# Another cyclic order of the steps on all engines of a gated delta-rule and expert kernel, with four places for expert weights

## The chip, the cores and the metric

The kernel runs on all 8 cores of one Trainium2 chip. The time is device microseconds of the slowest core, the median of several runs. Each core computes 128 rows of the output (a quarter of one of two sequences) and shares nothing with the others.

## The reference, cut to what matters

```python
xn = layernorm(x)                                   # x: (2, 512, 256), float32
q, k, v = (silu(short_conv(xn @ W, conv_w)) for ...) # 16 heads of 128, 4 taps
g = -exp(A_log) * softplus(xn @ Wfa @ Wfb + dt_bias)
beta = sigmoid(xn @ Wb)
q, k = l2norm(q) * D ** -0.5, l2norm(k)
def step(S, (qt, kt, vt, gt, bt)):                  # over the 512 positions
    S = S * exp(gt)[..., :, None]
    u = (vt - kt @ S) * bt
    S = S + outer(kt, u)
    return S, qt @ S
s = (rmsnorm(o, w) * sigmoid(xn @ Wga @ Wgb)) @ Wo
# 64 experts of width 64, top 8 by router, softmax weights W, and a shared expert
inter = silu(gate) * up * W
f = einsum(inter, dp_w) + sigmoid(xn @ sh_gate1) * shared(xn)
out = x + s * silu(f)
```

## The kernel before

A core holds up to 512 positions (4 chunks of 128, `NC`) and needs outputs for the last 128 (`TAIL`). The scan is done in chunks. For each head the decayed products of keys with keys and queries are built in seven levels of doubling block size: `level(u, l)` on TensorE (PE) writes to a bank `LV`, and VectorE (`queries`) and GpSimd (`keys`, `total`) scale the operands for the next level. The triangular inverse is built beside it: `inv_w(u, l)` (PE), `copy_w` (ScalarE), `inv_t(u, l)` (PE), `inverse` and `turn_t` (VectorE). Levels 0 to 4 are products of 32-column or 32x32 tiles of the array, level 5 is too, level 6 is of 64 rows or columns. Then a chain over the chunks, full-array products of 128 columns: `old` (PE), `right` (VectorE), `solve` (PE), `copy_u` (ScalarE), `grow` (PE), `state` (VectorE). `read_out`, the normalised output, `turn_o` and `out_project` end a head. `project_z/k/v/q` make the inputs of a head (up to 512 columns, full array) with convolution taps on ScalarE (first tap, `tap_k`...) and VectorE (`conv_*`, three more). ScalarE's functions need four table loads a cycle.

The 64 experts are dealt over the 16 heads: two pairs a head (`PPU`), a "unit" of gate and up products (`expert_gate_up`, 8 rows of 128 columns on PE each), `expert_silu` (ScalarE), `expert_hidden` (VectorE), `expert_weigh` (GpSimd), and `expert_down` (PE).

Each engine runs one written order of calls inside `for i in range(HEADS + 8)`; `run(step, i - n, ...)` issues a step of head `i - n` if there is such a head. So all heads go through one cycle of steps, several heads at once, and within an engine nothing is reordered. `after(engine, step, u)` waits for a step of head u by a semaphore. On PE, `run_or_idle` issues a product of zeros into the accumulator (L647) for heads that no longer exist, as long as `i < LAST_IDLE` (22). Both projections' and experts' weights have two places each, refilled by SyncE's queue: `refill(load_..., i - n)` waits for the step of head u - 2 that frees the place.

Lines of the profile: L372 `project_z`, L378 `project_k`, L386 `project_v`, L395 and L396 `project_q`, L444 and L448 levels 0 to 4, L437 level 5, L430 level 6, L405 `norms`, L476 / L471 / L466 `inv_w` 1 to 4 / 5 / 6, L500 / L495 / L490 `inv_t` likewise, L510 `inv_x`, L536 `old`, L547 `solve`, L557 `grow`, L565 and L566 `read_out`, L582 gate/up, L590 down, L570 `turn_o`, L575 `out_project`. ScalarE: L1074 table loads, L1117 `tap_v`, L1122 `tap_q`, L1138 `silu_v`, L1157 copy_w5, L1152 copy_w6, L1164 other copy_w, L1205 `copy_u`, L1237 `copy_o`.

Of the kernel before, what the change touches and what calls it, by code (L numbers as in the profile page):

```python
# [14 lines left out]
P = 128  # L15
BATCH, SEQ, HID = 2, 512, 256
HEADS, D = 16, 128
# [14 lines left out]
LAST_IDLE = HEADS + 6  # L32
# [14 lines left out]
assert TAIL == CH == P and PPU * HEADS == PAIRS  # L47


def build(nc, x_in, wproj, wout, wab, wrouter, wshared, wsh_down, wgu, wdown, consts_in, masks, route_dram, out):  # L50
    with ExitStack() as ctx:
# [36 lines left out]
        gu = sb("gu", P, 2, PPU, KT, 2, P)  # L88
        dw = sb("dw", P, 2, PPU, HID)
# [32 lines left out]
        sg = ring("sg", 2, PPU * TAIL)  # L122
# [88 lines left out]
        d_wbc = [sem(f"d_wbc{i}") for i in range(2)]  # L211
        d_wp, d_gu, d_dw, d_wo = [[sem(f"{n}{i}") for i in range(2)] for n in ("d_wp", "d_gu", "d_dw", "d_wo")]
# [3 lines left out]
        def loaded(eng, slots, u):  # L216
            eng.wait_ge(slots[u % 2], 16 * (u // 2 + 1))
# [83 lines left out]
        def _(sp):  # L301
# [11 lines left out]
            def load_gate_up(u):  # L313
                after(sp, "expert_up", u - 2)
                after(sp, "expert_gate", u - 2)
                sp.dma_start(gu[:, u % 2, :, :, :, :].rearrange("p a k g c -> p (a k g c)"),
                             wgu[u * P:(u + 1) * P, :]).then_inc(d_gu[u % 2], 16)

            def load_down(u):
                after(sp, "expert_down", u - 2)  # L320
                sp.dma_start(dw[:, u % 2, :, :].rearrange("p a h -> p (a h)"),
                             wdown[u * P:(u + 1) * P, :]).then_inc(d_dw[u % 2], 16)

            def load_route(u):
                after(sp, "expert_weigh", u - 2)
                rows = route_dram.rearrange("(n e) t -> e n t", e=2)
                for e in range(2):
                    sp.dma_start(wbc[e * INNER:(e + 1) * INNER, PPU * u:PPU * (u + 1), :],
                                 rows[e:e + 1, PPU * u:PPU * (u + 1), :].to_broadcast([INNER, PPU, TAIL]))                        .then_inc(d_wbc[u % 2], 16)
# [23 lines left out]
            for i in range(2, HEADS + 8):  # L353
# [10 lines left out]
        def _(pe):  # L364
            mm = pe.matmul

            def project_z(u):

                loaded(pe, d_wp, u)
                after(pe, "copy_k", u - 2)  # L370
                after(pe, "expert_hidden", u - 1)
                mm(FB[0][:, :], weight(u, 6), fa[:, :], start=True, stop=True).then_inc(done["project_z"], 1)  # L372
# [204 lines left out]
            def expert_gate_up(u, g):  # L577
                loaded(pe, d_gu, u)
                after(pe, "plus_z", u)
                for a in range(PPU):  # L580
                    for k in range(KT):
                        m = mm(FB[0][:, (g * PPU + a) * TAIL:(g * PPU + a + 1) * TAIL], gu[:, u % 2, a, k, g, :],  # L582
# [3 lines left out]
            def expert_down(u):  # L586
                loaded(pe, d_dw, u)
                after(pe, "expert_weigh", u)
                for a in range(PPU):
                    m = mm(acc_f, sg(u)[:, a * TAIL:(a + 1) * TAIL], dw[:, u % 2, a, :], start=False,  # L590
                           stop=False)
# [61 lines left out]
            for i in range(HEADS + 8):  # L653

                run(grow, i - 6, 2)
                run(turn_k, i - 5)
                run(level, i - 4, 0)
                if i == 4:
                    finish_prologue()
                run(norms, i - 4)  # L660
                run(inv_w, i - 5, 5)
                run(old, i - 6, 3)
                run_or_idle(expert_down, i - 5)
                run_or_idle(project_k, i - 3, 0)
                run(solve, i - 6, 3)
                run(inv_t, i - 5, 5)
                run(inv_x, i - 5)
                run(read_out, i - 6)
                run(level, i - 4, 1)
                run(inv_w, i - 5, 6)  # L670
                run(out_project, i - 7)
                run_or_idle(project_z, i - 3)
                run(level, i - 4, 2)
                run(inv_t, i - 5, 6)
                run(turn_o, i - 6)
                run(turn_v, i - 4)
                run_or_idle(project_k, i - 3, 1)
                run(solve, i - 5, 0)
                if i == 4:
                    clear_inverse()  # L680
                run(inv_w, i - 4, 1)
                run(level, i - 4, 3)
                run(inv_t, i - 4, 1)
                run(grow, i - 5, 0)
                run_or_idle(project_q, i - 3)
                run(old, i - 5, 1)
                run_or_idle(expert_gate_up, i - 3, 1)
                run(solve, i - 5, 1)
                run(inv_w, i - 4, 2)
                run(level, i - 4, 4)  # L690
                run(inv_t, i - 4, 2)
                run(grow, i - 5, 1)
                run_or_idle(project_v, i - 2, 0)
                run(inv_w, i - 4, 3)
                run(level, i - 4, 5)
                run(inv_t, i - 4, 3)
                run(old, i - 5, 2)
                run_or_idle(expert_gate_up, i - 3, 0)
                run(solve, i - 5, 2)
                run(inv_w, i - 4, 4)  # L700
                run(level, i - 4, 6)
                run(inv_t, i - 4, 4)
                run_or_idle(project_v, i - 2, 1)

        @block.vector
        def _(ve):
# [276 lines left out]
            for i in range(HEADS + 8):  # L983
                run(turn_t, i - 2, 0)
                run(keep_p, i - 2, 2)
                run(queries, i - 2, 3)
                run(queries, i - 2, 4)
                run(keep_p, i - 2, 3)
                run(state, i - 3, 0)
                run(inverse, i - 2, 1)  # L990
                run(right, i - 3, 1)
                run(turn_t, i - 2, 1)
                run(conv_q, i - 1, 1)
                run(conv_q, i - 1, 2)
                run(keep_b, i - 2, 3)
                run(conv_q, i - 1, 3)
                run(conv_k, i - 1, 1)
                run(keep_p, i - 2, 4)
                run(inverse, i - 2, 2)
                run(turn_t, i - 2, 2)  # L1000
                run(queries, i - 2, 5)
                run(conv_k, i - 1, 2)
                run(state, i - 3, 1)
                run(conv_k, i - 1, 3)
                if i == 1:
                    shared_hidden()
                run(inverse, i - 2, 3)
                run(keep_b, i - 2, 4)
                run(right, i - 3, 2)
                run(turn_t, i - 2, 3)  # L1010
                run(queries, i - 2, 6)
                run(keep_p, i - 2, 5)
                run(decay, i - 1)
                run(expert_hidden, i - 1)
# [449 lines left out]
```

## Time and profile before

| | us |
|---|---|
| median of 3 runs (lowest, highest) | 442.24 (441.73, 445.54) |
| the profiled execution, its own time | 444.94 |
| its span on the slowest core (all cores 430.9 to 443.1) | 443.1 |
| TensorE busy | 399.6 (90%) |
| VectorE busy | 317.7 (72%) |
| ScalarE busy | 297.8 (67%) |
| GpSimd busy | 139.9 (32%) |
| mean granted TensorE clock, cores 0 to 3 / 4 to 7 (median) | 0.975 / 0.978 |

Busy shares are means over the whole span, start and end included, so they understate the middle. TensorE's products overlap, and the ends that the profile gives are modelled: the price of a piece of TensorE work is read from its start to the start of the next piece, not from its duration. In a timeline an idle time in brackets is the one just before the row, with what ended it; "issue" means that nothing that the profile shows was waited for. The profile is of the slowest core, core 3.

### The profile page before, as it was taken

The numbers are of one execution on the slowest core, as the hardware profiler recorded it, in microseconds if no ns is written. First come the engines' busy times: TensorE is split into PE (matmuls) and PEld (weight loads), VectorE is DVE, ScalarE is ACT, GpSimd is POOL, SyncE is SP. The second block draws the span as 40 slices with busy tenths as digits, with TensorE's granted clock in tenths as the row PEclk, the third lists the DMA queues.
The fourth block names the chain that finished last, engine by engine and source line by source line (L and its number), as shares of the span: only waits on it lengthen the run. The fifth ranks groups of instructions, "written<-read, shape, count | busy, mean of one in ns | idle before, by whom it ended". The sixth has DMA issues, their size and how long they took to land.

```text
span 443.1 us, 24100 instructions; the slowest of 8 cores (430.9 to 443.1 us)
## 1 busy us (share of the span) xinstructions
PE 399.6 (90%) x9929; PEld 301.7 (68%) x9929; DVE 317.7 (72%) x1097; ACT 297.8 (67%) x676; POOL 139.9 (32%) x267
## 2 busy tenths in 40 slices
PE   0959899889989899999999999999999999998984
PEld 0535467658777677777777777777777778786753
DVE  3251587868868588878787888878887888885432
ACT  3274495867858496969787777868786878782312
POOL 2001243423333143434333433334333343334000
PEclk9995799998989899999999999999999999999699
DMA  5700204040502204030304040404040212000000
GB/s 150 236 0 5 74 16 123 16 120 16 131 16 61 80 17 134 17 134 18 134 16 135 16 134 16 134 17 134 16 123 23 85 64 84 15 4 17 3 13 13
DMA packets 15100, 28.35 MB, mean 64 GB/s; under 512 B 1680, under 2 KB 8592, under 8 KB 14992
## 3 DMA queue, kind: packets, MB, share of 16 engines
q1 hardware_dynamic: 14992, 26.81, 20.4%
q8 instruction: 80, 1.31, 1.2%
q14 instruction: 28, 0.23, 0.2%
HBM read 26.64 MB, written 0.16 MB: 60 GB/s over the span
## 4 chain that ended last, share of the span: by engine, by line
PE 81%; issue 7%; ACT 6%; DVE 4%; DMA 1%; DVEq 0%; ACTq 0%
PE LV L444 6%; PE FB L582 6%; PE FB L378 6%; PE IA L500 6%; PE IA L476 5%; PE FB L386 5%; PE CHB L536 4%; PE CHB L547 4%; PE CHB L557 3%; PE ACC L590 3%; PE LV L430 3%; PE FB L372 3%; PE ACC L647 3%; PE ACC L575 2%; PE IA L466 2%
## 5 line engine op out<-in xcount | busy, mean ns | idle before, releaser
L1341 POOL TENSOR_TENSOR kq<-kq,tot 128x256 f32<-128x256 f32 x96 | 65.8, 686 | 225.0 <-PE LV L444 166.5
L1074 ACT ACT_TABLE_LOAD x68 | 87.2, 1283 | 2.0 <-PEq L1456 0.7
L789 DVE TENSOR_TENSOR KpQ<-KpQ,tot 128x320 f32<-128x320 f32 x96 | 51.0, 531 | 25.3 <-PE LV L444 25.3
L1205 ACT ACTIVATE U<-CHB,scal 128x128 f32<-128x128 f32 x64 | 23.4, 365 | 40.5 <-PE CHB L547 40.5
L444 PEld LDWEIGHTS LV<-KpQ,kq 128*32 128x32 f32 x2560 | 29.1, 112 | 26.8 <-issue 18.4
L444 PE MATMUL LV<-KpQ,kq 128*32 128x16 f32 (+1 forms) x2560 | 37.9, 189 | 6.2 <-DVE KpQ L741 3.5
L722 DVE SCALAR_TENSOR_TENSOR act_v<-FB,wpc,act_v 128x511 f32<-128x511 f32 (+2 forms) x48 | 35.7, 743 | 8.4 <-ACT act_v L1117 8.1
L476 PEld LDWEIGHTS IA<-Tr,Bs 32*32 32x32 f32 x2048 | 23.6, 109 | 25.6 <-issue 20.0
L500 PE MATMUL IA<-TP,Ws 32*32 32x16 f32 x2048 | 30.8, 181 | 7.3 <-issue 5.5
L476 PE MATMUL IA<-Tr,Bs 32*32 32x16 f32 x2048 | 30.8, 182 | 6.0 <-issue 5.8
L582 PE MATMUL FB<-xT,gu 128*128 128x128 f32 x256 | 36.0, 286 | 0.0
L714 DVE SCALAR_TENSOR_TENSOR kq<-FB,wpc,kq 128x511 f32<-128x511 f32 (+2 forms) x48 | 35.4, 737 | 0.1
L386 PE MATMUL FB<-xT,wpc 128*128 128x512 f32 x64 | 34.3, 620 | 1.1 <-ACT gate L1090 1.1
L1326 POOL TENSOR_TENSOR tot<-tot 128x160 f32<-128x160 f32 (+2 forms) x96 | 34.7, 362 | 0.0
L378 PE MATMUL FB<-xT,wpc 128*128 128x512 f32 x64 | 34.4, 620 | 0.0
L500 PEld LDWEIGHTS IA<-TP,Ws 32*32 32x32 f32 x2048 | 23.5, 107 | 15.4 <-issue 9.4
L582 PEld LDWEIGHTS FB<-xT,gu 128*128 128x128 f32 x256 | 33.4, 203 | 0.5 <-issue 0.5
L1164 ACT ACTIVATE Ws<-IA 128x64 f32<-128x64 f32 x64 | 14.1, 221 | 23.9 <-PE IA L476 23.4
L890 DVE SCALAR_TENSOR_TENSOR R<-vT,scal,CHB 128x128 f32<-128x128 f32 x48 | 16.7, 347 | 16.1 <-PE CHB L536 15.6
L536 PE MATMUL CHB<-S,KpQ 128*128 128x128 f32 x96 | 23.1, 324 | 1.3 <-issue 0.9
L557 PE MATMUL CHB<-U,ksT 128*128 128x128 f32 x96 | 22.6, 316 | 1.0 <-ACT U L1205 0.9
L1182 ACT ACTIVATE Tf<-TP 32x160 f32<-32x160 f32 x64 | 21.2, 331 | 2.2 <-DVE TP L866 1.7
(177 smaller groups left out, 914.7 us busy)
## 6 DMA issues: line engine op xcount, KB each, us to landing
wpc<-wproj SPq DMA_DIRECT2D x16, 518.0 KB, 5.6
gu<-wgu SPq DMA_DIRECT2D x16, 512.0 KB, 5.0
dw<-wdown SPq DMA_DIRECT2D x16, 256.0 KB, 2.9
wo<-wout SPq DMA_DIRECT2D x16, 128.0 KB, 3.8
wbc<-route_rows SPq DMA_DIRECT2D x32, 64.0 KB, 2.7
xw<-x SPq DMA_DIRECT2D x1, 512.0 KB, 4.3
pro<-wab SPq DMA_DIRECT2D x1, 256.0 KB, 3.2
mask<-masks SPq DMA_DIRECT2D x1, 224.0 KB, 6.3
```

The lines of the kernel that those rows point to most:

```text
L378: mm(FB[1][:, :], weight(u, 2 + k), xT[:, k, :], start=k == 0, stop=k == KT - 1)\
L386: mm(FB[2][:, :], weight(u, 4 + k), xT[:, k, :], start=k == 0, stop=k == KT - 1)\
L444: m = mm(packed(bank[block_of(b), at:at + n * HT], n, s), k[:, c, b, :], seconds(q[:, c:c + n, b, :], s), start=True, stop=True)
L476: m = mm(split(bank_w[own, c * HT:(c + 1) * HT], s), Bs[own, l, c, :], first(Tr[own, c, :], s), start=True, stop=True)
L500: m = mm(split(bank_t[own, c * HT:(c + 1) * HT], s), Ws[own, c, :], second(TP(u)[own, c, :], s), start=True, stop=True)
L536: mm(ch_r, chunk(KpQ(u), c), S(2 * u + c % 2), start=True, stop=True).then_inc(done[f"old{c}"], 1)
L557: mm(ch_s, chunk(ksT(u), c), U(2 * u + c % 2), start=True, stop=True).then_inc(done[f"grow{c}"], 1)
L582: m = mm(FB[0][:, (g * PPU + a) * TAIL:(g * PPU + a + 1) * TAIL], gu[:, u % 2, a, k, g, :], xT[:, k, T0:SEQ], start=k == 0, stop=k == KT - 1)
L722: stt(act_v(u)[:, j:SEQ], FB[2][:, 0:SEQ - j], tap_of(u, 2, TAPS - 1 - j), act_v(u)[:, j:SEQ], ALU.mult, ALU.add).then_inc(done[f"conv_v{j ...
L789: tt(q, q, by.to_broadcast([P, (EXT - lo) // (2 * s), s]), ALU.mult).then_inc(done[f"queries{l}"], 1)
L1074: ac.preload_act_table_set(name)
L1341: tt(k, k, by.to_broadcast([P, hi // (2 * s), s]), ALU.mult).then_inc(done[f"keys{l}"], 1)
```

## The change

Every engine gets another order of calls. The head offsets differ (PE's now go from `i` to `i - 4` and not from `i - 2` to `i - 7`), but the stages that share a turn are much the same. `EXPERT_PLACES` names for each unit a turn and a slot; all 16 units are in slot 0, so `unit(i, 1)` is -1 always and the calls for slot 1 issue nothing. `UNITS = 4` gives gate/up weights, down weights and the hidden activations `sg` four places for two. Some waits are added on PE. `LAST_IDLE` becomes `HEADS + 3`, with the loop running to `HEADS + 13`. Beyond that every step's own instructions are the same.

```diff
-LAST_IDLE = HEADS + 6
+LAST_IDLE = HEADS + 3
+UNITS = 4
+EXPERT_PLACES = [(0, 0), (1, 0), (2, 0), (3, 0), (4, 0), (5, 0), (6, 0), (7, 0), (8, 0), (9, 0), (10, 0), (11,
+                 0), (12, 0), (13, 0), (14, 0), (15, 0)]
+def unit(i, slot):
+
+    return EXPERT_PLACES.index((i, slot)) if (i, slot) in EXPERT_PLACES else -1
...
-        gu = sb("gu", P, 2, PPU, KT, 2, P)
-        dw = sb("dw", P, 2, PPU, HID)
+        gu = sb("gu", P, UNITS, PPU, KT, 2, P)
+        dw = sb("dw", P, UNITS, PPU, HID)
...
-        sg = ring("sg", 2, PPU * TAIL)
+        sg = ring("sg", UNITS, PPU * TAIL)
...
-                refill(load_out, i - 8)
-                refill(load_route, i - 5)
-                refill(load_down, i - 5)
-                refill(load_gate_up, i - 5)
+            for i in range(2, HEADS + 13):
+                refill(load_route, unit(i - 6, 0))
+                refill(load_down, unit(i - 6, 0))
                 refill(load_projections, i - 4)
...
+                refill(load_out, i - 6)
+                refill(load_gate_up, unit(i - 5, 1))
+                refill(load_gate_up, unit(i - 4, 0))
...
             def project_z(u):
                 loaded(pe, d_wp, u)
+                after(pe, "plus_z", u - 1)
                 after(pe, "copy_k", u - 2)
-                after(pe, "expert_hidden", u - 1)
+                after(pe, "expert_hidden", last_unit(u - 1, 1))
...
             def turn_k(u):
                 after(pe, f"keys{LEV}", u)
-                after(pe, "expert_hidden", u + 1)
+                after(pe, "plus_z", u + 1)
+                after(pe, "expert_hidden", last_unit(u + 1, 0))
...
             def expert_gate_up(u, g):
+                i, slot = EXPERT_PLACES[u]
                 loaded(pe, d_gu, u)
-                after(pe, "plus_z", u)
+                after(pe, "plus_z", i)
+                after(pe, "copy_k", i - 2 + slot)
+                after(pe, "expert_hidden", u - 1)
```

The order on PE, as added (a line that names slot 1 issues nothing):

```diff
+    run(inv_t, i - 3, 4)
+    run(level, i - 2, 0)
+    if i == 2:
         finish_prologue()
+    run(norms, i - 2)
+    run(old, i - 4, 3)
+    run(turn_k, i - 3)
+    run_or_idle(expert_down, unit(i - 3, 0))
+    run_or_idle(project_k, i - 1, 0)
+    run(solve, i - 4, 3)
+    run(inv_w, i - 3, 5)
+    run(level, i - 2, 1)
+    run(inv_t, i - 3, 5)
+    run(inv_x, i - 3)
+    run(read_out, i - 4)
+    run_or_idle(project_z, i - 1)
+    run(inv_w, i - 3, 6)
+    run(level, i - 2, 2)
+    run(inv_t, i - 3, 6)
+    run(turn_v, i - 2)
+    run_or_idle(project_k, i - 1, 1)
+    run(turn_o, i - 4)
+    if i == 2:
         clear_inverse()
+    run(inv_w, i - 2, 1)
+    run(level, i - 2, 3)
+    run(inv_t, i - 2, 1)
+    run(solve, i - 3, 0)
+    run_or_idle(project_q, i - 1)
+    run(grow, i - 3, 0)
+    run_or_idle(expert_down, unit(i - 3, 1))
+    run(inv_w, i - 2, 2)
+    run(level, i - 2, 4)
+    run(inv_t, i - 2, 2)
+    run(old, i - 3, 1)
+    run_or_idle(expert_gate_up, unit(i - 1, 0), 1)
+    run_or_idle(project_v, i, 0)
+    run(solve, i - 3, 1)
+    run(inv_w, i - 2, 3)
+    run(level, i - 2, 5)
+    run(inv_t, i - 2, 3)
+    run(grow, i - 3, 1)
+    run(out_project, i - 4)
+    run_or_idle(expert_gate_up, unit(i - 1, 0), 0)
+    run_or_idle(expert_gate_up, unit(i - 1, 1), 0)
+    run(old, i - 3, 2)
+    run(level, i - 2, 6)
+    run_or_idle(expert_gate_up, unit(i - 1, 1), 1)
+    run(inv_w, i - 2, 4)
+    run(solve, i - 3, 2)
+    run_or_idle(project_v, i, 1)
+    run(grow, i - 3, 2)
```

On ScalarE and VectorE:

```diff
+    run(exp_e, i - 4)
+    run(copy_u, i - 6, 1)
+    run(copy_w, i - 5, 3)
+    run(silu_kq, i - 4)
+    run(square, i - 4)
+    if i == 4:
         finish_prologue()
+    run(expert_silu, unit(i - 4, 0))
+    run(copy_w, i - 5, 4)
+    run(copy_u, i - 6, 2)
+    run(tap_v, i - 3)
+    run(silu_v, i - 4)
+    run(gate_exp, i - 6)
+    run(quads, i - 5)
+    run(copy_k, i - 5)
+    run(log_n, i - 4)
+    run(copy_w, i - 5, 5)
+    run(copy_u, i - 6, 3)
+    run(half_n, i - 4)
+    run(copy_x, i - 5)
+    run(out_square, i - 6)
+    run(out_log, i - 6)
+    run(out_rms, i - 6)
+    run(copy_w, i - 5, 6)
+    run(plus_z, i - 3)
+    run(copy_v, i - 4)
+    run(copy_w, i - 4, 1)
+    run(copy_o, i - 6)
+    run(copy_u, i - 5, 0)
+    run(expert_silu, unit(i - 4, 1))
+    run(tap_q, i - 3)
+    run(copy_w, i - 4, 2)
+    run(tap_k, i - 3)
+    run(gate_plus, i - 3)
...
+    run(out_variance, i - 5)
+    run(conv_v, i - 2, 3)
+    run(other_half, i - 3)
+    run(keep_b, i - 3, 1)
+    run(inverse, i - 3, 0)
+    run(len_n, i - 3)
+    run(out_miss, i - 5)
+    run(out_correct, i - 5)
+    run(turn_t, i - 3, 0)
+    run(out_factor, i - 5)
+    run(out_scale, i - 5)
+    run(inverse, i - 4, 6)
+    run(keep_p, i - 3, 1)
+    run(keep_p, i - 3, 2)
+    run(queries, i - 3, 3)
+    run(keep_b, i - 3, 2)
+    run(inverse, i - 3, 1)
+    run(turn_t, i - 3, 1)
+    run(queries, i - 3, 4)
+    run(keep_b, i - 3, 3)
+    run(state, i - 4, 0)
+    run(conv_q, i - 2, 1)
+    run(conv_q, i - 2, 2)
+    run(conv_q, i - 2, 3)
+    run(inverse, i - 3, 2)
+    run(conv_k, i - 2, 1)
+    run(right, i - 4, 1)
+    run(turn_t, i - 3, 2)
+    run(queries, i - 3, 5)
+    run(keep_p, i - 3, 3)
+    run(conv_k, i - 2, 2)
+    run(keep_p, i - 3, 4)
+    run(conv_k, i - 2, 3)
+    if i == 2:
         shared_hidden()
+    run(keep_b, i - 3, 4)
+    run(queries, i - 3, 6)
+    run(state, i - 4, 1)
+    run(keep_b, i - 3, 5)
+    run(inverse, i - 3, 3)
+    run(turn_t, i - 3, 3)
+    run(right, i - 4, 2)
+    run(decay, i - 2)
+    run(queries, i - 3, 7)
+    run(keep_p, i - 3, 5)
+    run(keep_b, i - 3, 6)
+    run(keep_p, i - 3, 6)
+    run(state, i - 4, 2)
+    run(expert_hidden, unit(i - 2, 0))
+    run(inverse, i - 3, 4)
+    run(queries, i - 2, 1)
+    run(right, i - 4, 3)
+    run(turn_t, i - 3, 4)
+    run(diag, i - 2)
+    run(eps_n, i - 2)
+    run(recip_n, i - 2)
+    run(conv_v, i - 1, 1)
+    run(scale_n, i - 2)
+    run(expert_hidden, unit(i - 2, 1))
+    run(eps_q, i - 2)
+    run(conv_v, i - 1, 2)
+    run(queries, i - 2, 2)
+    run(inverse, i - 3, 5)
+    run(inv_half, i - 2)
+    run(keep_p, i - 2, 0)
+    if i == 2:
         shared_gated()
+    run(keep_b, i - 2, 0)
```

On GpSimd `keys` of one head now run in turn with `total` of the next.

## Rows read from the trace of the kernel before

**Rows 1.** The page: its first line and busy time, share, instructions of TensorE.
```profile
span 443.1 us, 24100 instructions; the slowest of 8 cores (430.9 to 443.1 us)
...
PE 399.6 (90%) x9929; PEld 301.7 (68%) x9929; DVE 317.7 (72%) x1097; ACT 297.8 (67%) x676; POOL 139.9 (32%) x267
```

**Rows 2.** Stretches of one cycle: length, busy PE, PEld, DVE, ACT, POOL, clock, DMA.
```profile
197.23:220.38 23.15, 22.32 (x617) 17.29 (x615) 19.11 (x68) 17.91 (x42) 8.71 (x17) 1.00 0.20 72
...
359.37:381.71 22.34, 22.03 (x616) 17.02 (x615) 19.13 (x67) 17.93 (x42) 8.35 (x17) 1.00 0.17 51
```

**Rows 3.** Timeline of TensorE in one cycle: start, duration, engine, line, operation.
```profile
360.04 0.39 PE L536 MATMUL CHB<-S,KpQ 128*128 128x128 f32 x2
360.26 1.06 PE L582 MATMUL FB<-xT,gu 128*128 128x128 f32 x8
...
362.63 0.49 PE L557 MATMUL CHB<-U,ksT 128*128 128x128 f32 x2
...
363.91 0.44 PE L476 MATMUL IA<-Tr,Bs 32*32 32x16 f32 x32
364.28 0.49 PE L437 MATMUL LV<-KpQ,kq 128*32 128x32 f32 x16
364.87 0.31 PE L500 MATMUL IA<-TP,Ws 32*32 32x16 f32 x15
...
370.23 0.46 PE L444 MATMUL LV<-KpQ,kq 128*32 128x16 f32 x32
...
373.80 0.34 PE L495 MATMUL IA<-TP,W 32*32 32x32 f32 x10
...
374.97 0.46 PE L444 MATMUL LV<-KpQ,kq 128*32 128x16 f32 x32
375.36 0.68 PE L466 MATMUL IA<-T,B 64*64 64x64 f32 x8
375.96 0.70 PE L575 MATMUL ACC<-wo,oscT 128*128 128x256 f32 x2
...
379.04 1.02 PE L378 MATMUL FB<-xT,wpc 128*128 128x512 f32 x2
379.90 0.38 PE L547 MATMUL CHB<-vT,Tf 128*128 128x128 f32 x2
380.22 0.44 PE L476 MATMUL IA<-Tr,Bs 32*32 32x16 f32 x32
```

**Rows 4.** Timeline of ScalarE in the same cycle.
```profile
360.24 0.37 ACT L1122 ACTIVATE kq<-FB,wpc 128x128 f32<-128x128 f32 x1 [0.79 <-PE FB L396]
...
364.61 0.20 ACT L1164 ACTIVATE Ws<-IA 128x64 f32<-128x64 f32 x1
...
368.44 0.62 ACT L1138 ACTIVATE act_v<-act_v 128x512 f32<-128x512 f32 x1
...
371.97 0.28 ACT L1157 ACTIVATE W<-IA 128x128 f32<-128x128 f32 x1
...
372.38 0.67 ACT L1117 ACTIVATE act_v<-FB,wpc 128x512 f32<-128x512 f32 x1
...
376.18 0.38 ACT L1152 ACTIVATE W<-IA 64x256 f32<-64x256 f32 x1
...
380.74 0.23 ACT L1164 ACTIVATE Ws<-IA 128x64 f32<-128x64 f32 x1 [0.65 <-PE IA L476]
```

**Rows 5.** Timeline of TensorE, a stall within `inv_t3` in an earlier cycle.
```profile
203.67 0.44 PE L500 MATMUL IA<-TP,Ws 32*32 32x16 f32 x31 [0.74 <-issue]
```

**Rows 6.** Timeline of the end, TensorE and ScalarE.
```profile
435.85 2.76 PE L647 MATMUL ACC<-xT,zeros 128*128 128x256 f32 x12
436.06 0.37 ACT L1237 ACTIVATE oscT<-CHB,const_sb 128x128 f32<-128x128 f32 x1 [1.44 <-PE CHB L570]
...
438.45 0.59 PE L575 MATMUL ACC<-wo,oscT 128*128 128x256 f32 x2
```

**Rows 7.** Timeline of TensorE at the start: `level2` of head 0.
```profile
47.51 0.46 PE L444 MATMUL LV<-KpQ,kq 128*32 128x16 f32 x32 [1.82 <-DVE KpQ L789]
```

More of the change, by code:

```diff
@@ L46, with last_unit @@
 NORM_AT = LV5_AT + NX * TILE
-assert TAIL == CH == P and PPU * HEADS == PAIRS
+UNITS = 4
+EXPERT_PLACES = [(0, 0), (1, 0), (2, 0), (3, 0), (4, 0), (5, 0), (6, 0), (7, 0), (8, 0), (9, 0), (10, 0), (11,
+                 0), (12, 0), (13, 0), (14, 0), (15, 0)]
+assert TAIL == CH == P and PPU * HEADS == PAIRS == PPU * len(EXPERT_PLACES)
+def unit(i, slot):
+    return EXPERT_PLACES.index((i, slot)) if (i, slot) in EXPERT_PLACES else -1
+def last_unit(i, slot):
+    return sum(place <= (i, slot) for place in EXPERT_PLACES) - 1
 def build(nc, x_in, wproj, wout, wab, wrouter, wshared, wsh_down, wgu, wdown, consts_in, masks, route_dram, out):
@@ L649, in _ @@
             pe.wait_ge(pro_a, PA_GA)
[L653 to L658, printed above, removed]
-                    finish_prologue()
[L660 to L679, printed above, removed]
-                    clear_inverse()
[L681 to L703, printed above, removed]
@@ L1143, in expert_silu @@
                 after(ac, "expert_up", u)
-                after(ac, "expert_down", u - 2)
+                after(ac, "expert_down", u - UNITS)
                 A(sg(u), FB[0][:, 0:PPU * TAIL], ACT.Silu).then_inc(done["expert_silu"], 1)
@@ L1269, in finish_prologue @@
                 A(route_t, CHB[0:EXPERTS, P:P + TAIL], ACT.Copy).then_inc(pro_a, 1)
-            for i in range(HEADS + 8):
-                run(copy_u, i - 4, 2)
-                run(copy_w, i - 3, 4)
-                run(square, i - 2)
-                if i == 2:
-                    finish_prologue()
-                run(silu_v, i - 2)
-                run(gate_exp, i - 3)
-                run(quads, i - 3)
-                run(copy_w, i - 3, 5)
-                run(log_n, i - 2)
-                run(tap_v, i - 1)
-                run(copy_k, i - 3)
-                run(copy_u, i - 4, 3)
-                run(half_n, i - 2)
-                run(copy_x, i - 3)
-                run(out_square, i - 4)
-                run(out_log, i - 4)
-                run(out_rms, i - 4)
-                run(copy_w, i - 3, 6)
-                run(plus_z, i - 1)
-                run(copy_o, i - 4)
-                run(copy_v, i - 2)
-                run(copy_w, i - 2, 1)
-                run(copy_u, i - 3, 0)
-                run(tap_k, i - 1)
-                run(tap_q, i - 1)
-                run(copy_u, i - 3, 1)
-                run(copy_w, i - 2, 2)
-                run(gate_plus, i - 1)
-                run(exp_e, i - 1)
-                run(copy_w, i - 2, 3)
-                run(silu_kq, i - 1)
-                run(expert_silu, i - 1)
```

139 lines of the change are left out of this document (40 added, 99 removed).

## The prediction

> **What bounds the kernel now.** I read the page's busy shares first, then the busy time by stretches cut at one step of the cycle, then one cycle of the PE timeline beside ScalarE's, and the two ends. TensorE (PE) is busy 399.6 of 443.1 us [rows 1]. Cut from one `project_q` to the next, a cycle (one head's worth of every step) lasts 23.15 us in the middle and 22.34 us near the end; PE is busy 22.32 and 22.03 us of these, VectorE (DVE) 19.11 and 19.13, ScalarE (ACT) 17.91 and 17.93 [rows 2]. So PE's queue sets the pace, and a cycle is the sum of PE's pieces from start to start plus what it is made to wait. Some fifteen such full cycles carry the time: whatever the new order adds to one counts 15 times, whatever it changes at an end counts once.
>
> The starts of PE's pieces give their prices [rows 3]. A 512-column projection with full-array pieces on both sides takes 379.90 - 379.04 = 0.86 us; the one-product steps of the state chain (`old`, `solve`, `grow`) take 0.22 us with a full piece behind (360.04 to 360.26), and 0.32 us where a tiled piece follows (379.90 to 380.22). A 256-column out projection entered from a tiled piece takes 0.54 us (375.96 to the next start; two 128-column products of 0.22 and a boundary of 0.10). So each passage between tiled and full-array pieces costs about **0.10 us**. One `level` takes 0.39 us (374.97 to 375.36), an `inv_w` of four tiles 0.37 (363.91 to 364.28), the 64-row `inv_w6` 0.60 (375.36 to 375.96).
>
> Pieces alone make 22.0 us. The 1.1 us beside it in a 23.15 us cycle is mostly one stall that no other engine ends, 0.74 us of "issue" in the middle of `inv_t3` [rows 5], with some loss around it.
>
> **The change, part by part.**
>
> *Fewer passages.* In the old cycle full-array pieces stand in eight runs: v1-grow2-turn_k; old3-down-k0-solve3; read_out; out-z; turn_o-turn_v-k1-solve0; grow0-q-old1-gate/up-solve1; grow1-v0; old2-gate/up-solve2. In the new one there are seven: old3-turn_k-down-k0-solve3; read_out-z; turn_v-k1-turn_o; solve0-q-grow0; old1-gate/up-v0-solve1; grow1-out-gate/up-old2; solve2-v1-grow2. One run less is two passages less: 2 x 0.10 = 0.2 us a cycle, **-3.0 us** over 15. Passages from one tiled shape to another I count at nothing: `level1` ahead of the 64-row `inv_w6` goes by in 0.39 us, no longer than tiled work of its size elsewhere. The Trainium skill (TensorEngine Tiling (Array Packing), Key Properties) says that any change of tiling mode drains TensorE. By that rule the changes between tiled shapes would count too; there are 27 changes of shape in the old cycle and 26 in the new, and this term would be half, -1.5 us. Despite the change's title no unit is placed in slot 1, so the calls with slot 1 issue nothing, and the expert products are in the same runs as other full pieces.
>
> *Three ScalarE copies get less cover.* PE asks for the copy of each tile product two pieces later.
> (a) `inv_w6`, `level2`, `inv_t6` now stand together; before, the out projection and the z projection lay between. ACT started its copy of `inv_w1` 0.52 us after that group's start (380.22 to 380.74), 0.08 us after its last modelled end (0.44) [rows 3, 4]. The 64-row group lasts 0.68, its copy 0.38, and PE goes on 0.06 us after a copy (364.61 + 0.20 to 364.87). That is 0.68 + 0.08 + 0.38 + 0.06 = 1.20 us, against 0.60 + 0.39 = 0.99 us that PE needs to get to `inv_t6`: **0.21 us** of wait.
> (b) `inv_w5`, `level1`, `inv_t5` likewise, and ACT comes late to this copy. After `project_v1` it has to do tap_v (0.6), silu_v, a table load, gate_exp and quads (368.44 to 371.97 = 3.53), copy_k (between 0.37 for 128 and 0.67 for 512 columns; I take 0.45), log_n (0.1), copy_w5 (0.28) [rows 4]. With 0.20 us to start (as `tap_q` behind `project_q`, 360.04 to 360.24) and 0.06 to hand over: 5.2 us. PE gets from the end of `project_v1` to `inv_t5` by grow2 0.32, inv_t4 0.37, level0 to solve3 (370.23 to 373.80) 3.57, turn_k 0.32, level1 0.39 = 4.97 us. Wait: **0.24 us**.
> (c) `inv_t3` already waits for ACT in the old order: `level5` to `inv_t3` takes 0.59 us (364.28 to 364.87), though the copy ends only 0.06 before it. ACT needs 364.87 - 360.04 = 4.83 us from the end of `project_q` (tap_q, gate_plus, table load, the two exponentials, copy_w3). The new order puts copy_u1 in front of copy_w3, one more copy of 128 columns, 0.37: 5.20 us. PE gets there by grow0 0.32, old1 to inv_t2 (360.04 to 362.63) 2.59 + 0.10 for the passage in front of old1, v0 0.86, inv_w3 0.37, level5 0.59 = 4.83 us. Wait 0.37; DVE does its first q tap some 0.1 us sooner, so I take **0.30 us**.
> Together 0.75 us a cycle, 11.2 us over 15, if nothing else ever delays PE. But PE is delayed: the issue stalls of 1.1 us a cycle give ACT time wherever they fall in (b) or (c), and these two stretches make 10 of 22 us; and a wait may take a stall's place. Bounds are 0 and 11.2; I take half, **+5.6 us**. Behind a waiting `inv_t` stand all later PE pieces, so each wait moves the cycle, and nobody else gets better cover from it.
>
> *The state chain.* solve2 to grow2 has only v1 between them now (0.32 + 0.86 = 1.18 us); solve0 to grow0 has q. A copy of 128 columns is 0.37, and with 0.1 and 0.06 for hand-overs solve to grow wants 0.9 us. Covered; cost 0. With v1 gone (in the drain) an idle product stands there and the 0.9 us shows, as it does now.
>
> *Waits added on PE* (`plus_z` before z and turn_k, `copy_k` and `expert_hidden` before gate/up): each names work done several us earlier (turn_k to z is over 4 us of PE work); 0, they are a few more instructions.
>
> *Four weight places, SP's order.* PE has not one wait for a weight transfer among the stretches read; the projections' slot still has two places and its load waits for the same steps, more than 15 us ahead of a 5.6 us transfer. gate/up and down now sit behind an out-weight load that waits for `out_project` of head u-2 (u-5 for the projections' turn), still most of a cycle early. 0, either way; four places buy room that nothing asked for.
>
> *The end.* Now PE issues six idle products (x12, 2.76 us) between `turn_o` and the last out projection, which starts at 438.45, while `copy_o` ended at 436.06 + 0.37 = 436.43 [rows 6]. In the new cycle `out_project` is of the same turn as `turn_o`, and that turn has no idle products (LAST_IDLE is now 19). The last product can start at 436.5: **-2.0 us**. The other idle products that vanish (27 become 14) lie within waits for copies; 0.
>
> *The start.* `level2` of head 0 waits 1.82 us for DVE's queries [rows 7], which stand behind a value tap whose tap_v comes late on ACT. The new ACT order does tap_v before silu_v and the logarithm, but puts the expert activation behind the prologue's work, and DVE's queries behind it. Bounds -1.8 and 0; I take **-1.0 us**.
>
> Sum: -3.0 + 5.6 - 2.0 - 1.0 = -0.4 us on a span of 443.1. The profiled execution took 444.94 where the median of the runs is 442.24, so on the median's scale 442.24 - 0.4 is about 442.
>
> **Rivals.**
> *R1, the waits don't show* (faster): DVE and ACT run ahead, or the stalls cover all: -6.0 us, 436.2. For it: ACT idles 22.34 - 17.93 = 4.4 us a cycle, so it has room to be early. Against: (a) depends on nothing but three adjacent pieces, and no stall covers it unless it falls right there. With luck in the issue stalls (next) down to 430.
> *R2, the issue stalls move* (either sign): the stall sits in a tiled piece of very many short products (32 of them in 0.44 us) [rows 3, 5]. The new order changes which piece stands there. None at all would give 15 x 1.1 = 16 us back, two a cycle take as much. The Trainium skill (Runtime: NRT & Kernel Launch, Instruction fetch mechanics) calls the crossing of an instruction block mostly hidden; by that they would be no term at all, and this trace differs, with 0.74 us in a cycle. I hold an unchanged sum likeliest, as the number of tiled pieces is the same.
> *R3, the waits in full*: -6.0 + 11.2 = +5.2, 447.4, just slower.
> *R4, VectorE becomes the bound* (slower): it is busy 19.1 us a cycle and idle 4.04 of 23.15, 3.21 of 22.34 [rows 2]. Place: its long stretch from state2 through three value taps and the output scaling to queries3, which must end before `level3`. If its new order cannot use 5 us of a cycle, the cycle is 24.1 us and the time +14 us, 456. It decides from an idle time above 4.3 us a cycle (15 x 0.3 = 4.5 us, 1%). Against: it now manages a cycle of 22.34 us with 3.21 us idle, and most of its steps keep their neighbours.
>
> **How the numbers follow.** My forecast 0.42 (438 to 446). R1 with a lucky R2 0.28; R3 0.12, R4 0.10, an unlucky R2 0.08. A measurement of this kernel tells some 1% (4.4 us) from no change: faster 0.28, same 0.42, slower 0.30. The range leaves out the far ends of R2 and R4: 433 to 452. Time 442.
>
> **What would show it.** In the new trace: a `solve` step with a passage on both sides at 0.32 and seven runs a cycle; PE waits "<- ACT" at the lines of `inv_t` and `inv_w`, (a) 0.2 us every cycle; full cycles of 22.9 to 23.4 us between two `project_q`; last out projection within 0.1 us of `copy_o`. If cycles are 23.1 with no ACT wait, the stalls took their place. PE waiting for DVE at `level3` or `turn_o` in each cycle, or issue stalls of over 1.5 us, would make the prediction wrong; so would more table loads on ScalarE than the four a cycle that both orders have.

## The result and the profile after

The new order is slower: 464.89 us (median of 4; 458.88 to 466.94) against 443.89 us (median of 4, measured with it). The ratio is 1.044, 95% interval 1.036 to 1.053. The forecast was 442 us, range 433 to 452. Some executions of each kernel fall into a slower state of the chip, with a lower granted clock on the cores of one die; the ratios, and all medians from here on, are of the others alone (458.88 and 463.42 us for the new kernel, so 461.15).

The page of the new kernel, its first line and busy times (they answer to [rows 1]):

```profile
span 457.1 us, 24088 instructions; the slowest of 8 cores (437.9 to 457.1 us)
...
PE 400.6 (88%) x9903; PEld 300.2 (66%) x9903; DVE 316.4 (69%) x1097; ACT 299.4 (65%) x676; POOL 145.6 (32%) x267
```

PE is busy 400.6 us, about as before, with 26 products fewer, all of them idle ones; the time in which it does nothing grew. Two cycles of the new kernel, each from one `project_q` to the next (columns as in [rows 2]; the first is the good one):

```profile
327.50:350.32 22.82, 22.14 (x616) 17.34 (x615) 19.22 (x69) 17.94 (x42) 8.92 (x17) 1.00 0.25 74
249.83:275.97 26.14, 23.53 (x616) 17.89 (x615) 18.98 (x68) 17.93 (x41) 8.90 (x17) 0.93 0.22 64
```

The good cycle is like the old ones (23.15 and 22.34 us); the bad one takes 3.3 us more, and 0.07 of its clock is gone. Of the 3.3 us, 1.95 us is a longer stall (2.55 us at 267.35, where the good cycle has 0.60 at 342.73), and 1.4 us is the same 616 products running longer, busy 23.53 and not 22.14 us. The table of TensorE's waits in the new kernel, line, what ended the wait, us in total, times, longest:

```profile
PE LV L463 <- issue: 23.4, 14, 3.8
...
PE FB L414 <- issue: 1.6, 1, 1.6
PE IA L519 <- issue: 1.1, 2, 0.7
...
PE IA L495 <- issue: 0.7, 2, 0.4
```

L463 is `level` 0 to 4, L414 `project_q`, L519 and L495 the small `inv_t` and `inv_w`. The issue waits sum to 26.8 us; the same table of the old kernel had 5.8 + 5.5 + 1.5 + 0.9 + 0.5 = 14.2 us, none over 2.0 us. Timeline of TensorE around one such wait, in `level1`:

```profile
262.99 1.02 PE L397 MATMUL FB<-xT,wpc 128*128 128x512 f32 x2
263.85 0.38 PE L567 MATMUL CHB<-R,Tf 128*128 128x128 f32 x2
264.53 0.27 PE L463 MATMUL LV<-KpQ,kq 128*32 128x16 f32 x9
267.35 0.39 PE L463 MATMUL LV<-KpQ,kq 128*32 128x16 f32 x23 [2.55 <-issue]
```

Nine of the 32 products have run and then nothing for 2.55 us. No semaphore stands in the middle of such a group. The same stretch by the microsecond (last two columns: busy share of the DMA engines, GB/s):

```profile
263.90:264.90 1.00, 0.90 (x28) 0.67 (x27) 1.00 (x4) 0.94 (x5) 0.00 (x0) 1.00 0.98 386
264.90:265.90 1.00, 0.00 (x0) 0.00 (x0) 0.22 (x1) 0.70 (x4) 0.00 (x0) 1.00 0.40 151
265.90:266.90 1.00, 0.00 (x0) 0.00 (x0) 0.00 (x0) 0.00 (x0) 0.00 (x0) 1.00 0.03 12
266.90:267.90 1.00, 0.55 (x39) 0.51 (x41) 0.10 (x1) 0.00 (x0) 0.06 (x1) 1.00 0.00 0
267.90:268.90 1.00, 1.00 (x27) 0.96 (x21) 0.96 (x4) 0.27 (x1) 1.00 (x2) 0.84 0.09 16
268.90:269.90 1.00, 1.00 (x3) 0.33 (x2) 0.76 (x5) 0.48 (x3) 0.15 (x1) 0.50 0.00 0
```

The DMA engines are full with weights until about 265, then hardly anything moves, then PE goes on. After the stall, from about 268.6, the granted clock is at 0.50, the lower of its two levels (1.2 GHz). The page has a queue of its own for instructions, which come by DMA in blocks. The page's DMA section of the new kernel:

```profile
q1 hardware_dynamic: 14992, 26.81, 20.2%
q8 instruction: 80, 1.31, 1.2%
```

1.31 MB in 80 packets are 16 KB each, five a cycle. The trace has the start of each of these packets. One starts at 256.15, the next only at 265.15, where the median distance from one to the next (150 to 380 us) is 4.24 us; it takes 0.97 us, and PE goes on at 267.35, 2.20 us after its start. So it is each time: the nine issue stalls of over 1 us in this trace end 2.20 to 2.54 us after such a packet starts. That ties the stalls to the instruction blocks directly.

SyncE's queue in the next cycle, where the stall of 3.07 us follows at 294:

```profile
282.82 0.33 SPq L348 DMA_DIRECT2D wo<-wout  x1
283.24 0.55 SPq L331 DMA_DIRECT2D gu<-wgu  x1
283.84 1.24 SPq L343 DMA_DIRECT2D wbc<-route_rows  x2
285.13 0.59 SPq L336 DMA_DIRECT2D dw<-wdown  x1
285.96 0.33 SPq L326 DMA_DIRECT2D wpc<-wproj  x1
```

All weights of a turn go out in one 3.5 us stretch, held until then by the wait for `out_project`. In the old kernel the route rows went at 201.6 and the rest at 211.2 to 215.1:

```profile
211.21 0.33 SPq L321 DMA_DIRECT2D dw<-wdown  x1
211.64 0.38 SPq L316 DMA_DIRECT2D gu<-wgu  x1
212.25 0.33 SPq L311 DMA_DIRECT2D wpc<-wproj  x1
215.14 0.33 SPq L333 DMA_DIRECT2D wo<-wout  x1
```

So the old order bunches its three largest loads too, and they fill the DMA engines as well:

```profile
214.00:215.00 1.00, 1.00 (x11) 0.88 (x10) 1.00 (x3) 0.77 (x3) 1.00 (x2) 1.00 1.07 440
215.00:216.00 1.00, 1.00 (x14) 0.24 (x16) 0.93 (x5) 0.98 (x2) 0.37 (x1) 1.00 1.02 414
216.00:217.00 1.00, 1.00 (x41) 0.89 (x42) 1.00 (x3) 0.99 (x2) 0.53 (x1) 1.00 0.82 304
```

There too a block comes late, at 216.71 after 209.16, 7.55 us, but PE stays busy. In both orders a bunch holds up one block a cycle. In the new one the longest distances are greater (up to 10.39 us, against 7.55, between 150 and 380 us), and PE runs out before the block is there.

### The profile page after: what moved, and what is told of

Same layout as the page of the kernel before. It is cut to its first block, busy times and chain, and to the rows that moved or that the text cites. A ratio compares the mean times of both kernels' runs of the same rounds, so it can differ in the third digit from the quotient of the medians.

```text
span 457.1 us, 24088 instructions; the slowest of 8 cores (437.9 to 457.1 us)
## 1 busy us (share of the span) xinstructions
PE 400.6 (88%) x9903; PEld 300.2 (66%) x9903; DVE 316.4 (69%) x1097; ACT 299.4 (65%) x676; POOL 145.6 (32%) x267
## 3 DMA queue, kind: packets, MB, share of 16 engines
q8 instruction: 80, 1.31, 1.2%
## 4 chain that ended last, share of the span: by engine, by line
PE 81%; issue 8%; ACT 6%; DVE 3%; DMA 1%; ACTq 0%; DVEq 0%
PE LV L463 7%; PE FB L605 6%; PE FB L405 6%; PE FB L397 6%; PE IA L495 5%; PE IA L519 5%; PE CHB L567 5%; PE FB L391 4%; PE CHB L556 4%; PE CHB L577 3%; PE ACC L613 3%; PE IA L509 3%; PE LV L449 2%; PE FB L537 2%; PE IA L485 2%
## 5 line engine op out<-in xcount | busy, mean ns | idle before, releaser
L1369 POOL TENSOR_TENSOR kq<-kq,tot 128x256 f32<-128x256 f32 x96 | 72.3, 753 | 212.2 <-PE LV L463 183.7
L815 DVE TENSOR_TENSOR KpQ<-KpQ,tot 128x320 f32<-128x320 f32 x96 | 51.0, 531 | 26.6 <-PE LV L463 24.7
L463 PE MATMUL LV<-KpQ,kq 128*32 128x16 f32 (+1 forms) x2560 | 41.6, 192 | 28.2 <-issue 23.4
L463 PEld LDWEIGHTS LV<-KpQ,kq 128*32 128x32 f32 x2560 | 31.4, 115 | 37.2 <-issue 28.9
L892 DVE COPY_PREDICATED TP<-mask,IA 128x64 f32<-128x64 uint32 x64 | 15.5, 242 | 29.2 <-PE IA L519 29.0
L495 PEld LDWEIGHTS IA<-Tr,Bs 32*32 32x32 f32 x2048 | 22.7, 108 | 18.5 <-issue 11.3
L1191 ACT ACTIVATE Ws<-IA 128x64 f32<-128x64 f32 x64 | 14.3, 223 | 28.1 <-PE IA L495 26.8
L1354 POOL TENSOR_TENSOR tot<-tot 128x160 f32<-128x160 f32 (+2 forms) x96 | 29.9, 311 | 1.5
L495 PE MATMUL IA<-Tr,Bs 32*32 32x16 f32 x2048 | 29.4, 181 | 1.0 <-issue 0.7
L519 PE MATMUL IA<-TP,Ws 32*32 32x16 f32 x2048 | 28.4, 181 | 1.2 <-issue 1.1
L1354 POOL TENSOR_TENSOR tot<-E 128x320 f32<-128x320 f32 x16 | 11.5, 719 | 53.2 <-ACT E L1134 53.2
L519 PEld LDWEIGHTS IA<-TP,Ws 32*32 32x32 f32 x2048 | 22.1, 107 | 7.7 <-ACT Ws L1191 1.9
L567 PEld LDWEIGHTS CHB<-R,Tf 128*128 128x128 f32 x96 | 16.9, 192 | 15.1 <-issue 12.4
```

Source lines behind the costliest of these rows:

```text
L463: m = mm(packed(bank[block_of(b), at:at + n * HT], n, s), k[:, c, b, :], seconds(q[:, c:c + n, b, :], s), start=True, stop=True)
L495: m = mm(split(bank_w[own, c * HT:(c + 1) * HT], s), Bs[own, l, c, :], first(Tr[own, c, :], s), start=True, stop=True)
L519: m = mm(split(bank_t[own, c * HT:(c + 1) * HT], s), Ws[own, c, :], second(TP(u)[own, c, :], s), start=True, stop=True)
L567: mm(ch_u, Tf(u)[:, c, :], R(2 * u + c % 2) if c else chunk(vT(u), 0), start=True, stop=True)\
L815: tt(q, q, by.to_broadcast([P, (EXT - lo) // (2 * s), s]), ALU.mult).then_inc(done[f"queries{l}"], 1)
L1354: tt(totals(u, l), by[:, :, 0], by[:, :, 1], ALU.mult).then_inc(done[f"total{l}"], 1)
```

## The experiments

Theory T: a block of instructions that PE comes to while weights fill the DMA engines is late. Rival Q: the order as such costs, by waits for ScalarE and VectorE. Rival P came up later: the extra waits used as a probe cost by themselves. Theory T2 came later too: the place of the block changes costs something by itself, and a bunch of transfers on top. Ratios are to the old kernel measured beside each, with 95% intervals; where none is given, medians are compared.

**Transfers taken out of the new order (e1) and of the old one (e2).**

```diff
-                sp.dma_start(wpc[:, u % 2, :], wproj[u * P:(u + 1) * P, :])...
+                n = WPC if u < 2 else 4
+                sp.dma_start(wpc[:, u % 2, 0:n], wproj[u * P:(u + 1) * P, 0:n])...
```

and likewise for `gu`, `dw`, `wo`.

> The new order, with every refill of projection, gate/up, down and output weights cut to 4 columns per row (the first loads whole; so later heads compute with stale weights), all waits and calls kept. Theory T: PE's stalls of 2.5 to 3.8 us inside level1 are its instruction blocks waiting behind the burst of weight transfers; without the burst they fall under 0.5 us a cycle, cycles take 22.0 to 22.5 us and the time is 425 to 438 us. Rival Q: the order itself (waits for ScalarE and VectorE) makes it slower; then cycles stay near 24 to 27 us and the time near 460 us.

> The old order with the same cut of all weight refills (later heads compute with stale weights). T: its smaller issue stalls (14 us in all) go too, 425 to 435 us, and the gap to the new order without transfers is what the order alone is worth: within 5 us, by my forecast of the parts the new one 6 us faster to 5 us slower. Q: the gap between the two stays at 15 to 20 us.

New 432.46 us, ratio 0.977 (0.972 to 0.983); old 435.29 us, ratio 0.984 (0.979 to 0.989). The new order falls by 29 us, the old by 8. Every run of the new one (up to 433.78) is then under every run of the old (from 434.28), though the two intervals overlap. Q is out. TensorE's waits in e1:

```profile
PE LV L467 <- issue: 5.6, 13, 0.9
...
PE IA L518 <- ACT W L1188: 1.8, 8, 0.4
PE IA L499 <- issue: 1.7, 4, 0.6
```

The stalls in the levels (L467 here) are still there, 13 of them, but 0.9 us at most. What is left of them is not the transfers' doing. In the old order (e2) most of them stay:

```profile
PE IA L504 <- issue: 6.8, 12, 1.1
PE LV L441 <- issue: 3.0, 5, 1.0
```

Its issue waits sum to 12.8 us, against 14.2 with the transfers, so the expectation that they would go too was wrong, and what the 8 us consist of stays open.

**The loads held apart, in the new order (e3) and the old one (e5).** In e3:

```diff
-                refill(load_route, unit(i - 6, 0))
-                refill(load_down, unit(i - 6, 0))
                 refill(load_projections, i - 4)
...
-                refill(load_out, i - 6)
-                refill(load_gate_up, unit(i - 5, 1))
-                refill(load_gate_up, unit(i - 4, 0))
+                after(sp, "expert_down", i - 7)
+                refill(load_down, i - 5)
+                after(sp, "project_z", i - 5)
+                refill(load_gate_up, i - 4)
+                after(sp, "solve0", i - 7)
+                refill(load_out, i - 7)
+                refill(load_route, i - 5)
```

> The new order with all transfers whole, but SyncE's four weight loads of a cycle held apart: down after an expert_down, gate/up after a project_z, output and route rows after a solve0, projections as before. T: no burst is longer than some 2 us, so a block of instructions is late by at most 2 us: cycles of 22.3 to 23 us, 432 to 446 us. Q: unchanged, 460 to 467 us.

438.84 us, ratio 0.991 (0.987 to 0.994): the whole loss is gone with the computing engines' order and the bytes untouched, and the kernel takes 0.9% less than the old one. SyncE's queue in e3:

```profile
301.35 0.33 SPq L336 DMA_DIRECT2D dw<-wdown  x1
305.50 0.33 SPq L331 DMA_DIRECT2D gu<-wgu  x1
310.39 0.33 SPq L348 DMA_DIRECT2D wo<-wout  x1
310.77 1.22 SPq L343 DMA_DIRECT2D wbc<-route_rows  x2
316.32 0.33 SPq L326 DMA_DIRECT2D wpc<-wproj  x1
```

> The old order on all computing engines, but SyncE's loads of gate/up and projection weights moved apart from the down weights (gate/up after the same head's project_v, projections after project_z). Theory T (an instruction block that comes due during a burst of weight transfers is late, and its lateness grows with the burst): the early 1.4 to 2.0 us stalls shrink, 434 to 443 us. Rival D (only the total traffic matters, not when it comes): no change, 441 to 446 us.

In e5 the gate/up load went ahead of the route and down loads, `after(sp, "project_v1", i - 5)` ahead of it, and `after(sp, "project_z", i - 5)` ahead of the projections' load. 439.48 us, ratio 0.997 (0.993 to 1.001): no difference that can be told, though the median fell into T's range alone. The old order had little to gain here.

**Two places instead of four (e8).** `UNITS = 2`.

> The new order with two places for gate/up, down weights and hidden activations in place of four, all calls where they are. T as I have it: the burst is made by SyncE's call order (all loads of a turn behind the wait for out_project), not by the four places, so 458 to 468 us. Rival U: the four places removed the waits that spread the loads; with two, the loads come apart again and the time falls to 440 to 450 us.

457.32 us, ratio 1.036 (1.031 to 1.041), the longest stall of `level` 3.1 us: much as with four. Its loads still go out together (287.03 to 290.71 in one cycle). It is SyncE's order of calls that bunches the loads, not the number of places. U is out.

**Where the blocks change (e4, e6, e7, e9, e10, e11, e12, e15).**

```diff
             pe.wait_ge(d_const, 16)
+            for n in range(128):
+                pe.wait_ge(d_const, 16)
             for h in range(2):
```

> The new order unchanged, but with 128 fulfilled waits put on PE in the prologue (while PE waits for the normalised input anyway), which moves the places in the cycle at which PE comes to a new block of instructions by half a block. T: the stalls move to other pieces and their sum changes by over 5 us one way or the other, most likely down, to 440 to 458 us. Q: same time within 1%, 460 to 467 us, stalls where they were.

494.71 us against 443.29, 34 us over the new kernel, not under it. The stall has moved back from `level1` to the expert's down product, which is of the full array, and grown, up to 5.7 us (e4's timeline):

```profile
236.87 1.01 PE L613 MATMUL ACC<-dw,sg 128*128 128x256 f32 x2 [4.67 <-issue]
```

> The old order with 128 fulfilled waits on PE in the prologue, nothing else. T: the old order's few stalls were a matter of where its five block changes a cycle lie; moved by half a block, its time changes by over 5 us, to between 448 and 475 us, as the same edit cost the new order 30 us. Rival O (the old order is sturdy and only the new one is open to this): within 1%, 439 to 448 us.

461.09 us, ratio 1.045 (1.041 to 1.050). This edit alone costs the old order as much as the whole change did, so O is out.

> The new order with SyncE's loads held apart and with the 128 extra waits that made the unspaced one 30 us slower. T: no burst is long, so the place of the blocks matters little: 434 to 448 us, within 2% of the spaced kernel without the extra waits (438.8). If the waits themselves, or the place of the blocks alone, were what cost 30 us: 465 us and more.

452.95 us, ratio 1.028 (1.022 to 1.033). Spacing saves 42 of the 51 us that e4 lost, but it is above T's range: something other than bursts costs.

> The new order unchanged, with 192 fulfilled waits on PE in the prologue. Theory T: a stall is as long as the instruction block is late, and it is late if it is asked for during the burst. In the new order the burst starts some 18.9 us into PE's turn (counted from inv_t4) and lasts 7.6 us; without extra waits the fateful block is asked for about 3 us after the burst's start, with 128 less than 1 us after it (worst), with 192 just ahead of it, and the next one comes due when the burst is nearly over. So the stall almost goes, in spite of the burst: 438 to 452 us. Rival P (extra waits on PE simply cost time, 128 of them 30 us): 192 cost 45 us, 500 us and more.

474.23 us, ratio 1.072 (1.058 to 1.086): a miss. The stalls stand in `norms`, up to 4.2 us. My count of when a block is asked for was wrong; P did not fit either (more waits, less time than e4).

> The new order with all weight refills cut to 4 columns per row (later heads compute with stale weights) and the 128 extra waits that cost 30 us with the transfers. T: without the burst the place of the blocks costs only the prologue's 2 us and small stalls: 432 to 440 us. Rival P: 30 us over the same kernel without the waits (432.5), near 462 us.

452.83 us, ratio 1.016 (1.005 to 1.028), where e1 had 0.977. Neither 2 nor 30 us, but 17 by the ratios and 20 by the medians, of which 2 are the prologue's: the place of the blocks costs with hardly any transfers. Timeline of e10, the down product again:

```profile
214.84 0.59 PE L617 MATMUL ACC<-dw,sg 128*128 128x256 f32 x2 [1.38 <-issue]
```

> The new order, loads held apart, 192 extra waits. T: spacing made the kernel less open to where the blocks lie but not free of it (438.8 without extra waits, 453.0 with 128, of which 2 are the prologue's). Spaced loads of 1.5 to 2 us each can still make a block late by that: I expect between the two, 438 to 450 us.

457.71 us, ratio 1.034 (1.022 to 1.045), over the range.

> The old order with the weight refills cut to 4 columns per row (later heads compute with stale weights) and the 128 extra waits. Theory T2, after the same pair on the new order: a block change costs something by its place alone (a block of short tiled products is used up before the next one has come), and a burst of transfers on top. Then the extra waits still cost the old order something without transfers, but less than the 17 us they cost with them: 438 to 448 us. Theory T (bursts alone): 2 us for the prologue, 436 to 438 us. Rival P (the waits as such): 453 us.

457.65 us, ratio 1.029 (1.023 to 1.035); e2 had 0.984. The extra waits cost the old order 4.5% both with transfers and without them. T2's range was missed, and P was nearer to this number, so the two had to be told apart.

> The new order with 64 extra waits, which stay inside the prologue's idle time. T2: another place of the blocks, another time, stalls in another piece, between 450 and 495 us; no place is expected to bring the new order with its bunched loads below the old kernel's 443. Rival P: 465 + 15 = 480 us with stalls still at level1.

456.49 us (one execution), near the new kernel's 458.88, with the stalls in `inv_w5`, up to 3.4 us.

**A whole block (e13, e14, then e16, e17).**

> The old order with 256 fulfilled waits on PE in the prologue: a whole block of instructions more, so every change of block in the cycle lies where it did without them. T2 (the place of the block changes in the cycle sets the stalls): the cycles are as in the old kernel, 22.3 to 23.3 us late in the run, and only the prologue is some 6 to 9 us longer (192 waits made it 5.3 us longer): 448 to 455 us. Rival P (extra waits cost by their number: 128 cost 18 us): 475 us and more.

> The new order with 256 extra waits. T2: block changes where they are without any, so stalls at level1 as in the new kernel, and the prologue's 6 to 9 us: 468 to 477 us, less than with 128 (495). Rival P: 128 cost 30 us, 256 cost 60: 510 us and more.

464.34 us (one execution) against 441.84, and 491.84 us, ratio 1.109 (1.099 to 1.119). Both are over T2's ranges and under P's. T2's premise was wrong: the page of e12 counts 24164 instructions and that of its twin without waits 24100, so 128 waits are 64 instructions, and 256 waits are 128. With blocks of 256 instructions, which e16 and e17 then bore out, 256 waits are half a block and not a whole one. The stalls' places say the same: 64 waits more moved them back by about 32 instructions each time (in the new order: level1, inv_w5, down, norms with 7 products left, norms with 24 left; each product has a weight load with it).

> The old order with 512 extra waits. The traces of the runs with 128, 192 and 256 showed that two such waits take one instruction (64 instructions more for 128 waits), and that 64 waits move the stalls by 32 instructions. So 512 waits, not 256, are one whole block of 256 instructions. T2: the stalls are back where they were without any (inv_t3), the cycles last 22.3 to 23.5 us after the first few, and the rest is the prologue, longer by 0.053 us per wait beyond 10 us of cover, some 22 us: 460 to 468 us, less than with half as many waits (474.5). Rival P (extra waits cost by their number beyond the prologue): 495 us and more.

465.89 us, ratio 1.049 (1.043 to 1.056): twice the waits of e13, and 1.6 us more. The waits before PE's first product, in e13 and then in e16:

```profile
PE LV L603 <- issue: 18.9, 1, 18.9
PE LV L603 <- issue: 32.8, 1, 32.8
```

The prologue is 13.9 us longer, so all that follows takes 12 us less than in e13. The stall of e16 is in the old kernel's place, `inv_t3` with 29 products left, as at 227.14 in the old kernel ([rows 5] has it one cycle earlier, with 31):

```profile
247.52 0.43 PE L500 MATMUL IA<-TP,Ws 32*32 32x16 f32 x29 [1.14 <-issue]
```

PE starts its first product 32.8 us into the span and not at 10.4. Without these 22.4 us it would be 443.5, against 444.1 for the old kernel beside it. P is out.

> The new order with 512 extra waits, one whole block of instructions. T2: the stalls are back in level1 and 2.5 to 3.8 us long, cycles as in the new kernel (22 to 28 us, mean 24.7), and 22 us more in the prologue: 480 to 492 us. P: over 520 us.

477.1 us (476.17 and 478.04), ratio 1.075 (1.066 to 1.085), stalls back in `level1`, with 26 to 21 products left, up to 4.2 us. The first product starts at 32.9 us and not at 9.8; less these 23.1 us it is 454.0, some 7 us under the new kernel's time and 29 us under e14 with its own 9.3 us taken off. The stalls' places came back as expected; the time came out 3 us under T2's range.

## Why the prediction was wrong

**The failed step** is R2's, "I hold an unchanged sum likeliest, as the number of tiled pieces is the same". The forecast took the issue stalls as a fixed 1.1 us a cycle. They went from 14.2 to 26.8 us in the profiled executions, and the time at the lower clock that follows such idling came on top (mean granted clock 0.963 and 0.936 on the slowest cores). From the first `project_q` to the last the slowest core takes 345.69 us, where the old one took 328.34; PE is busy 320.98 us of these and not 313.32, and idle 24.7 and not 15.0. The number of tiled pieces was no measure of the stalls: they go by where the instruction blocks change, and in e4 they stand in a full-array product. R2 named the right term, and "two a cycle take as much", 16 us, was near its size, but I gave it 0.08 on the slow side, and the range left its end out. What made the stalls grow was no part of it.

**SP's order: "0, either way".** This was the second failure, and the cause of the first. I asked only whether a transfer arrives before it is needed. No weight came late. What came late was what shared the DMA engines with them. Without transfers the new order is 29 us faster, with spaced ones 22 us; the same edits gave the old order 8 and at most 3.

**The engines' order itself** came out near its forecast, in part by luck. Forecast at -0.4 us (-6.0 to +5.2), it is worth 432.46 - 435.29 = -2.8 us without transfers. Some of that is again the place of the stalls, as the issue waits sum to 9.3 us in e1 and 12.8 in e2. Of the three waits for copies, forecast at 0.75 us a cycle and halved, (a) came out smaller, (b) half as large and (c) not at all. The terms, on the new kernel's good cycle:

- *Fewer passages, -0.2 us a cycle*: the good cycle is 22.82 us; `level1` with its stall takes 1.22 us where it needs 0.39, which leaves 21.99, with two waits for copies of 0.15 (below) and 0.09 in it: 21.75 against some 21.95 for the old pieces. That is about the 0.2 us. By the Trainium skill's rule that every change of tiling mode drains (TensorEngine Tiling (Array Packing), Key Properties) it would have been 0.1; the rows are nearer to the count of full-to-tiled passages alone, though 0.1 us is within what adding up 45 pieces can miss.
- *(a) `inv_t6`, 0.21 us*: measured 0.15, `level2` to `inv_t6` 0.54 and not 0.39. The timeline of that cycle:

```profile
345.07 0.68 PE L485 MATMUL IA<-T,B 64*64 64x64 f32 x8
345.68 0.46 PE L463 MATMUL LV<-KpQ,kq 128*32 128x16 f32 x32
346.22 0.68 PE L509 MATMUL IA<-Tf,W 64*64 64x64 f32 x8
```

- *(b) `inv_t5`, 0.24 us*: behind the stall in `level1` nothing of it shows; with the stalls small (e1) 8 waits of 0.4 us at most, 1.8 us in all against the 3.6 forecast.
- *(c) `inv_t3`, 0.30 us more*: not there. `level5` to `inv_t3` takes 0.54 us (332.11 to 332.65), where the old one took 0.59. ScalarE started the added `copy_u` 0.29 us after the start of the second exponential and the tile's copy 0.25 us after that, so it paid less than a full copy's 0.37.
- *The end, -2.0 us*: the last out projection starts at 451.80, 0.05 us after `copy_o` (451.38 + 0.37). Right. From the last `project_q` to the end it takes 59.2 us against 61.0.
- *The start, -1.0 us*: `level2` waits no more, and the second part of the first `project_q` starts at 52.2 and not 53.8 us, although an issue stall of 1.6 us now stands just before it. -1.6 us is within the bounds; the stall was not foreseen.
- *Waits added, state chain*: no wait of their kind in the table. Right.

**R4**, VectorE: its busy time per cycle is 19.2 us, and no wait for it at `level3` showed. **R3** did not come to pass.

**The Trainium skill's rule on instruction fetch** (Runtime: NRT & Kernel Launch, Instruction fetch mechanics) has instructions streamed in blocks of 16 KB or 256 instructions, over a DMA queue that the sequencer drives itself; the 80 packets and the return of the stalls after 256 instructions agree. That a crossing is mostly hidden does not hold in this kernel: it cost up to 5.7 us (e4), and up to 1.7 us with hardly a transfer beside it (e12).

## What stays open

Why place alone costs 15 to 20 us beyond the prologue (e10, e12) is only argued: a block made mostly of short tiled products is used up before the next has come. The packets show when a block came, not when it was asked for, and no run made a block longer or shorter in time. Theory T, and T2 behind it, told the direction and the place of the stalls better than a time: e4, e7, e9, e10, e11, e12, e13 and e14 all came out above the range that they gave. Why the old order stays busy over a block that comes 7.55 us after the last is not shown either. Whether any place would spare the new order with its bunched loads is not known; of the five others tried, none came down to the old kernel's time (456.49 us with 64 waits; 454.0 with 512, the prologue's part taken off).

## What to carry to other kernels

Where one engine issues thousands of short instructions, its instruction stream is a client of the DMA engines: spread large loads over the cycle, even if each alone would be in time, and look for waits that nothing ends in the middle of a group. Before an order of steps is judged on such a kernel, measure it with the transfers cut as well, or at several places of the block changes: here an order that is no slower without transfers measured 4.4% slower with them, and waits in the prologue that change no result moved either order by 4% and more. The fastest kernel here with whole transfers is the new order with spaced loads, 0.991 of the old one (0.987 to 0.994); 128 waits in its prologue bring that to 1.028.

## What the runs showed of the hardware

- Instructions come in packets of 16 KB, 80 in this kernel; moving PE's program by 256 instructions brings the stalls back to their places (e16, e17), by 64 it costs 4.5% in the old order (e6) and 34 us in the new one (e4).
- Weights at 386 GB/s hold up such a block: it came 9.00 us after the one before, and PE went on 2.20 us after its packet had started. In `level` 0 to 4 the longest stall was 3.8 us with the transfers and 0.9 us without them in the same order.
- Two fulfilled waits in a row on PE count as one instruction (24100 and 24164 for 128 waits), and a wait costs about 0.053 us beyond what lies idle (first product at 15.7, 18.9 and 32.8 us for 192, 256 and 512 waits).
- The clock was at its lower level after the stall that ended at 267.35: granted 0.84 from 267.90, 0.50 from 268.90 to 271.90, 0.95 in the microsecond after that.
